# Attention of an audio tower: three of the twelve fp16 remainders move from VectorE to GpSimd

## The chip, the cores and the metric

The kernel runs on the 8 cores of one Trainium2 chip. No core talks to another: each computes its own stretch of tokens with the same program. The metric is the device time of the slowest core, in microseconds (us).

Engine names in the rows: PE is TensorE's matmul stream and PEld its weight loads, DVE is VectorE, ACT is ScalarE, POOL is GpSimd, SP is SyncE. SBUF is the on-chip memory, PSUM the eight accumulator banks that matmuls write. L1671 is line 1671 of the kernel.

## The reference

Seven convolutions with layer norms and gelu turn audio into tokens; then come one attention block and one mixture of experts. The change lies inside the attention, whose part of the reference is, cut down:

```python
qkv = (xb @ w_qkv.T).reshape(B, N, 3, H, hd).transpose(2, 0, 3, 1, 4)
q, k, v = qkv[0], qkv[1], qkv[2]
# token 0 of each sequence: ordinary attention
attn0 = softmax(einsum('bhqd,bhkd->bhqk', q[:, :, :1], k) * scale)
out0 = einsum('bhqk,bhkd->bhqd', attn0, v)
# all other tokens: values attend to values, both normed
vn = v / maximum(norm(v), EPS)
attn_vv = softmax(einsum('bhqd,bhkd->bhqk', vn[:, :, 1:], vn) * scale)
out_vv = einsum('bhqk,bhkd->bhqd', attn_vv, v)
out = concatenate([out0, out_vv], axis=2) @ w_proj.T + b_proj
h = h + out
```

There are 12 heads of 16 channels. The attention of the kernel runs over the batch (8 sequences) at one position: a core holds 48 positions of 8 sequences, 384 tokens, as three groups of 128.

## The kernel before

**Numbers in two halves.** Matmuls run in fp16. A value x of fp32 is given as a high half (x rounded to fp16) and a low half (x minus the high half, in fp16), and a product is the sum of three matmuls. So each softmax weight, exp(score/4), is needed as a high and a low half, both in SBUF (`P[0]` and `P[1]`, named weights_turned_high and weights_turned_low in the trace).

**The twelve units.** The value-value scores of a core are cut into twelve units (`UNITS_VV`): group, half of the heads, part of the heads; each holds three heads, a tile of 128 x 336. Units go through the engines in this order.

- TensorE, `vv_scores(n)`, L1495: three matmuls write unit n's scores to PSUM bank `VV_BANKS[n % 4]`. From unit 4 on it first waits until the bank's former unit, n - 4, has its low half (semaphore `p_low`).
- ScalarE, L1670: exp of the scores, written as fp16 to the high half (for units 5 and 9, `VV_VECTOR`, this isn't done). L1671: the same exp in fp32, written back over the scores in the bank (semaphore `ex`).
- VectorE, `split_unit(n)`: for units 5 and 9 a copy from the bank to the high half (L1839); for every unit the low half, L1841, bank minus high half (semaphore `p_low`). It reads the bank, and only VectorE and ScalarE do that here.

**The query part**, for the first token of each sequence, runs between the units, at places written out by hand:

```python
QS_AT, QD_AT, QX_AT = (3, 4), (3, 4), (4, 5)
QT_AT, QW_AT, QL_AT = (7, 8, 9), 8, 8
```

Behind units 3 and 4 TensorE makes the two query score tiles (`QS_AT`). Behind its work on units 3 and 4 VectorE takes their maximum (L1853) and subtracts it (L1854, `query_softmax`, `QD_AT`). Behind its work on units 4 and 5 ScalarE takes their exponential (L1675, `QX_AT`), in place in SBUF. Behind units 7, 8 and 9 TensorE turns them, one group at a time (L1503 and L1504, `query_weights_turn`, `QT_AT`; it waits for both exponentials). Behind unit 8 ScalarE copies the three turned groups to the high halves (L1680, `QW_AT`) and VectorE subtracts for their low halves (L1846, `query_weights_low`, `QL_AT`).

**What comes next.** `mix(g)` (L1512 to L1514) multiplies the weights of group g with the values: 36 matmuls per group. Before mix(0) TensorE waits for 4 low halves of units and for all three low halves of the query part; before mix(1) for 8, before mix(2) for 12. VectorE divides each by its sum (L1861, L1862, `mixed_over_sum`), TensorE turns the result (L1533, L1534) and multiplies it with the output projection (L1541 to L1546). Then come a layer norm (L1894 to L1899), the gate and nine experts (matmuls L1582 to L1586 and L1604 to L1608).

GpSimd's queue in this part of the program: it prepares constants and splits the values into halves (L1983, L1987, L1990, the last of which raises `v_split`, for which mix(0) waits), and then has nothing until the low halves of the nine experts' hidden tiles (L1993), one after another.

Of the kernel before, what the change touches and what calls it, by code (L numbers as in the profile page):

```python
# [11 lines left out]
ACT = mybir.ActivationFunctionType  # L12
ALU = mybir.AluOpType
# [1212 lines left out]
GPOS = POS_PAD // GROUPS  # L1226
TOK = BATCH * GPOS
# [18 lines left out]
VT_SCALAR = ((0, 2), (1, 2))  # L1246


QS_AT, QD_AT, QX_AT = (3, 4), (3, 4), (4, 5)
QT_AT, QW_AT, QL_AT = (7, 8, 9), 8, 8  # L1250
OVER_AT = 11
AGAIN_AT = (4, 6, 7)
# [8 lines left out]
NORMED_BANKS = ((0, 1), (2, 3))  # L1261

VV_VECTOR = (5, 9)
FAR = float(2.0 ** 100)
EXPERTS, INTER = 8, 128
NFE = EXPERTS + 1
# [3 lines left out]
def out_banks(n):  # L1270
# [2 lines left out]

TOKEN_SIGNALS = ("z_low z_v z_a tiny y6 t6 e6 h6 fl_in fl_t fl_e z pj h0 r2 padded qkv v_s k_s q_s mask vn_f vn vn_h vn_r v_split p_high p_high_a p_low kt kt_s qt qb vt vt_s vv ex "
                 "s0 s0in ex0 p0t p0_high p0_low av o ot ot_s ot_l op xn yt yh yl gate sig f1 f3 silu gated hid_high hid_low fo acc square v_raw vt_v").split()


def tokens_part(nc, keep, wt, out, S, link, out_left):  # L1280
# [3 lines left out]
    with ctx:  # L1284
        def sb(name, shape, dt=f32):
            return ctx.enter_context(nc.sbuf_tensor(name, shape, dt))
# [28 lines left out]
        m0 = sb("query_max", [128, 2, GROUPS])  # L1315
        S0 = sb("query_scores", [128, 2, NTOK])
        P = [sb(f"weights_turned_{name}", [TOK, GROUPS, HEADS, TOK], f16) for name in ("high", "low")]
        RZ = sb("one_over_sum", [TOK, GROUPS, HEADS])
        O = sb("mixed", [TOK, GROUPS, D])
        XH = sb("mixed_turned_high", [128, NTOK], f16)  # L1320
# [25 lines left out]
        def high_weights_count(n):  # L1346

            return sum((u in VV_VECTOR) == (n in VV_VECTOR) for u in range(n + 1))

        def unit_scores(n):  # L1350
            return B[VV_BANKS[n % len(VV_BANKS)]][:, 0:NTOK].rearrange("p (c q) -> p c q", c=CHUNKS)[:, :, GPOS:]
# [22 lines left out]
        def _(pe):  # L1374
# [108 lines left out]
            def vv_scores(n):  # L1483

                g, half, third = UNITS_VV[n]
                bank = VV_BANKS[n % len(VV_BANKS)]
                rows = slice(VSLOT * half, VSLOT * (half + 1))
                if n < len(VV_BANKS):
                    pe.wait_ge(S["vt_v"], 4)
                    pe.wait_ge(S["vt_s"], 2 if n >= 2 else 1)  # L1490
                else:
                    pe.wait_ge(S["p_low"], n - len(VV_BANKS) + 1)
                for k in range(3):
                    c = 3 * third + k
                    last = nc.tensor.matmul(B[bank][:, k * TOK:(k + 1) * TOK], VT[0][rows, c, g_cols(g)], VT[1][rows, c, g_cols(g)],  # L1495
                                            start=True, stop=True)
                last.then_inc(S["vv"], 1)
# [7 lines left out]

            def mix(g):
                pe.wait_ge(S["v_split"], 2)
                pe.wait_ge(S["p_low"], CHUNK * (g + 1))
                pe.wait_ge(S["p0_low"], GROUPS)
                for h in range(HEADS):  # L1510
                    o = B[MIX_BANKS[g]][:, h * (HD + 1):(h + 1) * (HD + 1)]
                    nc.tensor.matmul(o, P[0][:, g, h, :], vhl[:, 0, g, h, :], start=True, stop=False)  # L1512
                    nc.tensor.matmul(o, P[0][:, g, h, :], vhl[:, 1, g, h, :], start=False, stop=False)
                    last = nc.tensor.matmul(o, P[1][:, g, h, :], vhl[:, 0, g, h, :], start=False, stop=True)  # L1514
                last.then_inc(S["av"], 1)
# [104 lines left out]
        def _(act):  # L1620
# [46 lines left out]
            for n in range(len(UNITS_VV)):  # L1667
                act.wait_ge(S["vv"], n + 1)
                if n not in VV_VECTOR:
                    A(unit_weights(0, n), unit_scores(n), ACT.Exp, scale=0.25).then_inc(S["p_high_a"], 1)  # L1670
                A(unit_scores(n), unit_scores(n), ACT.Exp, scale=0.25).then_inc(S["ex"], 1)  # L1671
                for k, rows in enumerate((128, 64)):
                    if n == QX_AT[k]:
                        act.wait_ge(S["s0in"], k + 1)
                        A(S0[0:rows, k, :], S0[0:rows, k, :], ACT.Exp, scale=0.25).then_inc(S["ex0"], 1)  # L1675
                if n == QW_AT:

                    for g in range(GROUPS):
                        act.wait_ge(S["p0t"], max(g + 1, 2))
                        A(P[0][:, g, :, 0:GPOS], query_weights_turned(g), ACT.Copy).then_inc(S["p0_high"], 1)  # L1680
# [26 lines left out]
        def _(dve):  # L1707
# [155 lines left out]
                                RZ[:, g, :].unsqueeze(2).to_broadcast([TOK, HEADS, HD]), ALU.mult).then_inc(S["o"], 1)  # L1863

            for n in range(len(UNITS_VV)):
                split_unit(n)
                if n == OVER_AT:
                    mixed_over_sum(0)
                for k in range(2):
                    if n == QD_AT[k]:  # L1870
                        query_softmax(k)
                if n == QL_AT:
                    for g in range(GROUPS):
                        query_weights_low(g)
# [89 lines left out]
        @block.gpsimd  # L1964
        def _(pool):

            nc.gpsimd.memset(K[:], 0.0).then_inc(S["padded"], 1)
            nc.gpsimd.memset(V[:], 1.0).then_inc(S["padded"], 1)
            nc.gpsimd.memset(Q[:], 0.0).then_inc(S["padded"], 1)

            pool.wait_ge(S["tiny"], 1)
            for k in range(2):
                nc.gpsimd.tensor_tensor(VN[k][:].rearrange("p g h d -> p (g h) d")[:, :, 3 * HD:],
                                        wt["near_v"][:, k * GPOS:(k + 1) * GPOS].unsqueeze(1).to_broadcast([TOK, GROUPS * HEADS, GPOS]),
                                        no_bias[:].unsqueeze(1).to_broadcast([TOK, GROUPS * HEADS, GPOS]), ALU.add).then_inc(S["mask"], 1)

            flat = V[:].rearrange("p g h d -> p (g h d)")
            halves_v = vhl[:].rearrange("p k g h d -> p k (g h d)")
            pool.wait_ge(S["v_raw"], 2)
            pool.wait_ge(S["r2"], 1)  # L1980
            pool.wait_ge(S["padded"], 2)
            pool.wait_ge(S["vn_r"], 1)
            nc.gpsimd.tensor_tensor(V[:, :, :, 0:HD], raw[:].rearrange("p g (h d) -> p g h d", h=HEADS),  # L1983
                                    r2[:, 0:GROUPS].unsqueeze(2).unsqueeze(3).to_broadcast([TOK, GROUPS, HEADS, HD]), ALU.mult)\
                .then_inc(S["v_s"], 1)
            pool.wait_ge(S["v_s"], 1)
            nc.gpsimd.tensor_tensor(halves_v[:, 0, :], flat, no_bias[:].to_broadcast([TOK, GROUPS * HEADS * (HD + 1)]), ALU.add)\  # L1987
                .then_inc(S["v_split"], 1)
            pool.wait_ge(S["v_split"], 1)
            nc.gpsimd.tensor_tensor(halves_v[:, 1, :], flat, halves_v[:, 0, :], ALU.subtract).then_inc(S["v_split"], 1)  # L1990
            for n in range(NFE):
                pool.wait_ge(S["hid_high"], n + 1)
                nc.gpsimd.tensor_tensor(UL[:, n, :], U[n % 2][:], UH[:, n, :], ALU.subtract).then_inc(S["hid_low"], 1)  # L1993
# [128 lines left out]
```

## Time and profile before

| | us |
|---|---|
| three runs shown | 262.06, 262.78, 285.87 |
| their median | 262.78 |
| the profiled execution, its own time | 262.55 |
| its span on the slowest core (core 3), first to last instruction | 260.8 |
| spans of the 8 cores | 256.6 to 260.8 |
| busy on core 3: PE, DVE, ACT, POOL | 239.0, 208.8, 157.3, 140.9 |

The time of an execution is the span of its slowest core and some 1.75 us around it. All times of instructions are of core 3, counted from its first instruction. The attention stretch that the change touches lies between about 211.9 and 224.9 us.

### The profile page before, as it was taken

How to read it: one execution, taken by the hardware profiler on the slowest of the kernel's cores; microseconds unless marked ns; L12 is line 12 of the kernel's file. 1: busy time of each engine (PE TensorE's matmuls, PEld its weight loads, DVE VectorE, ACT ScalarE, POOL GpSimd, SP SyncE). 2: the span in 40 equal slices, each digit the busy share in tenths (PEclk: the TensorE clock that was granted, in tenths of full speed). 3: DMA queues.
4: the chain of work that ended last, by engine and by line, in shares of the span. 5: the costliest groups of instructions: out<-in, count | busy, mean ns of one | idle time of the engine just before them, and what ended most of it. 6: DMA issues, size and time to landing. Idle time of an engine off the chain costs nothing. (4 is left out here: it accounts for less than half of the span.)

```text
span 260.8 us, 7089 instructions; the slowest of 8 cores (256.6 to 260.8 us)
## 1 busy us (share of the span) xinstructions
PE 239.0 (92%) x2664; PEld 183.9 (71%) x2664; DVE 208.8 (80%) x722; ACT 157.3 (60%) x297; POOL 140.9 (54%) x164
## 2 busy tenths in 40 slices
PE   6999998999899999999998989899998996969994
PEld 2465967996898989899978987555354674836673
DVE  2586889999898998899875998966568968877975
ACT  2108689299668949877895763657112697625440
POOL 1513579659948857886886754293770050003351
PEclk9555899999999999999999999999999999599999
DMA  5601131014013103001700000000000000000001
GB/s 107 172 13 34 33 113 36 21 47 122 5 39 101 49 21 112 2 3 40 209 3 4 4 3 0 3 1 0 0 3 0 3 1 1 4 3 0 0 3 47
DMA packets 7555, 8.87 MB, mean 34 GB/s; under 512 B 1909, under 2 KB 6208, under 8 KB 7520
## 3 DMA queue, kind: packets, MB, share of 16 engines
q1 hardware_dynamic: 7326, 8.25, 11.2%
q8 instruction: 21, 0.34, 0.5%
q10 hardware_dynamic: 194, 0.16, 0.4%
q14 instruction: 14, 0.11, 0.1%
HBM read 6.76 MB, written 0.29 MB: 27 GB/s over the span
## 5 line engine op out<-in xcount | busy, mean ns | idle before, releaser
L441 POOL TENSOR_TENSOR act<-gelu,act 128x512 f16<-128x512 f32 (+2 forms) x91 | 94.9, 1050 | 46.3 <-ACT act L405 35.4
L613 PE MATMUL Y<-conv_w_high,act 128*128 128x128 f16 x1104 | 105.4, 221 | 4.1 <-POOL act L441 3.6
L613 PE MATMUL Y<-conv_w_low,act 128*128 128x128 f16 x552 | 97.3, 221 | 0.0
L613 PEld LDWEIGHTS Y<-conv_w_high,act 128*128 128x128 f16 x1104 | 88.5, 99 | 8.3 <-POOL act L441 5.7
L1084 ACT ACTIVATE gelu<-E,ident_and_gains,gain_scaled 128x512 f32<-128x512 f32 (+2 forms) x91 | 68.4, 759 | 41.8 <-PE E L657 22.0
L613 PEld LDWEIGHTS Y<-conv_w_low,act 128*128 128x128 f16 x552 | 54.6, 99 | 4.5 <-issue 0.9
L405 ACT ACTIVATE act<-gelu 128x512 f16<-128x512 f32 (+2 forms) x81 | 48.9, 610 | 0.8 <-POOL act L433 0.5
L872 DVE BATCH_NORM_STATS2 stats<-Y 128x6 f32<-128x256 f32 x96 | 36.4, 419 | 6.8 <-PE Y L613 6.5
L888 DVE TENSOR_TENSOR scaled<-Y,rsqrt_g 128x512 f32<-128x512 f32 (+3 forms) x49 | 30.6, 658 | 0.8
L635 PE MATMUL E<-ident_and_gains,scaled 128*128 128x128 f32 x186 | 28.7, 276 | 2.7 <-DVE scaled L888 2.3
L1993 POOL TENSOR_TENSOR hidden_low<-hidden,hidden_high 128x384 f16<-128x384 f32 x9 | 8.4, 931 | 35.4 <-ACT hidden_high L1704 35.4
L635 PEld LDWEIGHTS E<-ident_and_gains,scaled 128*128 128x128 f32 x186 | 20.5, 141 | 7.2 <-DVE scaled L888 4.7
L657 PE MATMUL E<-windows_stacked,w_stacked 120*128 120x512 f16 x44 | 17.2, 392 | 0.7 <-ACT gelu L1084 0.7
L663 PE MATMUL Y<-conv_w_high 128*128 128x512 f16 (+1 forms) x64 | 14.7, 369 | 0.0
L1084 ACT ACTIVATE E<-E,ident_and_gains,gain_scaled 128x512 f32<-128x512 f32 (+2 forms) x9 | 5.1, 596 | 11.8 <-PE E L635 11.8
L1378 PE MATMUL bank<-conv_w_high 128*128 128x512 f16 x46 | 11.1, 384 | 0.0
L1704 ACT ACTIVATE hidden_high<-hidden 128x384 f16<-128x384 f32 x9 | 4.7, 523 | 9.6 <-DVE hidden L1908 9.6
L663 PEld LDWEIGHTS Y<-conv_w_high 128*128 128x128 f16 x64 | 6.1, 99 | 5.7 <-issue 0.5
L1983 POOL TENSOR_TENSOR values_and_one<-values_as_they_come,attn_scale 128x576 f32<-128x576 f32 x1 | 1.1, 1146 | 14.9 <-DVE values_normed_halves L1831 14.9
L530 PE MATMUL Y<-idle_work 128*128 128x512 f16 x17 | 7.6, 579 | 1.2 <-DVE idle_work L809 1.2
L1917 DVE SCALAR_TENSOR_TENSOR resid<-bank,cw,resid 128x192 f32<-128x192 f32 x24 | 8.4, 411 | 0.2
L1841 DVE TENSOR_TENSOR weights_turned_low<-bank,weights_turned_high 128x336 f16<-128x336 f32 x12 | 5.9, 505 | 2.6 <-ACT bank L1671 2.6
(420 smaller groups left out, 441.7 us busy)
## 6 DMA issues: line engine op xcount, KB each, us to landing
windows_stacked<-windows_high_low SPq DMA_DIRECT2D x33, 40.0 KB
raw<-in_w SPq DMA_DIRECT2D x6, 192.0 KB, 2.8
raw<-in_w SPq DMA_DIRECT2D x12, 96.0 KB, 2.7
windows<-in_x SPq DMA_DIRECT2D x22, 40.0 KB
raw<-in_w SPq DMA_DIRECT2D x3, 288.0 KB, 3.5
conv_w<-in_wconv SPq DMA_DIRECT2D x1, 640.0 KB, 6.0
conv_w<-in_wconv SPq DMA_DIRECT2D x2, 192.0 KB, 3.9
w_qkv<-in_wqkv SPq DMA_DIRECT2D x1, 288.0 KB
```

What stands on the lines that cost most here:

```text
L405: ins = nc.scalar.activation(dst, src, ACT.Copy)
L441: ins = ops.tensor_tensor(act_cols(layer, 1, col, cols, s), gelu_place(u, n)[:, c:c + cols], act_cols(layer, 0, col, cols, s), ALU.subtract)
L613: last = nc.tensor.matmul(Y[YPAIR[g]][:, n, :], src[:, part, c:c + 255:2], wt_part[:, w + tap, :], start=(k == 0), stop=(k == 3 * taps - 1))
L635: last = nc.tensor.transpose(E[bank_of(u, n)][:, t * 128:t * 128 + 128], T[YPAIR[g]][:, place, :], ident[:])
L657: nc.tensor.matmul(E[bank_of(u, n)][:], W0P[:, c % 4, :], S[:, c // 4, :], start=True, stop=True)\
L663: nc.tensor.matmul(dst, WH[:, 0, :], WH[:, 0:tiles, :].rearrange("p t c -> p (t c)"), start=True, stop=True)
L872: made = nc.vector.bn_stats(stats[:, p, :], pair)
L888: nc.vector.tensor_tensor(T[YPAIR[g]][:, p, :], Y[YPAIR[g]][:, p, :], group_root[g][5][:, p].unsqueeze(2).to_broadcast([128, len(places), ...
L1084: ins = nc.scalar.activation(gelu_place(u, n)[:, c:c + cols], E[bank_of(u, n)][:, c:c + cols], ACT.Gelu, scale=gain_s[:, layer:layer + 1], ...
L1378: nc.tensor.matmul(B[7][:], WH[:, 0, :], WH[:, 0:COLS // CH, :].rearrange("p t c -> p (t c)"), start=True, stop=True)
L1917: ins = v.scalar_tensor_tensor(h0[:, g, :], pair(out_banks(n), g), cw[:, g, e:e + 1], h0[:, g, :], ALU.mult, ALU.add)
L1993: nc.gpsimd.tensor_tensor(UL[:, n, :], U[n % 2][:], UH[:, n, :], ALU.subtract).then_inc(S["hid_low"], 1)
```

## The change

Three of the twelve units (4, 6 and 8, `VV_POOL`) get a tile of their own in SBUF (`EX`), into which ScalarE writes their fp32 exponentials instead of back into the bank; GpSimd computes their low halves from there, and VectorE leaves them out. TensorE's waits follow: a bank whose former unit was 4 or 6 is free once its exponentials are taken, and mix(1) and mix(2) wait for GpSimd's low halves too (a new semaphore `p_low_pool`). `QX_AT` goes from (4, 5) to (5, 6): each query exponential on ScalarE comes one unit later.

```diff
-QS_AT, QD_AT, QX_AT = (3, 4), (3, 4), (4, 5)
+QS_AT, QD_AT, QX_AT = (3, 4), (3, 4), (5, 6)
...
+VV_POOL = (4, 6, 8)
...
+        EX = [sb(f"weights_of_unit{n}", [TOK, CHUNKS, TOK - GPOS]) for n in VV_POOL]
...
+        def pool_lows(n):
+            return sum(u in VV_POOL for u in range(n + 1))
+        def vector_lows(n):
+            return n + 1 - pool_lows(n)
...
             def vv_scores(n):
...
-                    pe.wait_ge(S["p_low"], n - len(VV_BANKS) + 1)
+                    before = n - len(VV_BANKS)
+                    if before in VV_POOL:
+                        pe.wait_ge(S["ex"], before + 1)
+                    else:
+                        pe.wait_ge(S["p_low"], vector_lows(before))
...
             def mix(g):
                 pe.wait_ge(S["v_split"], 2)
-                pe.wait_ge(S["p_low"], CHUNK * (g + 1))
+                pe.wait_ge(S["p_low"], vector_lows(CHUNK * (g + 1) - 1))
+                if pool_lows(CHUNK * (g + 1) - 1):
+                    pe.wait_ge(S["p_low_pool"], pool_lows(CHUNK * (g + 1) - 1))
                 pe.wait_ge(S["p0_low"], GROUPS)
...
-                A(unit_scores(n), unit_scores(n), ACT.Exp, scale=0.25).then_inc(S["ex"], 1)
+                kept = EX[VV_POOL.index(n)][:] if n in VV_POOL else unit_scores(n)
+                A(kept, unit_scores(n), ACT.Exp, scale=0.25).then_inc(S["ex"], 1)
...
             for n in range(len(UNITS_VV)):
-                split_unit(n)
+                if n not in VV_POOL:
+                    split_unit(n)
...
+            for k, n in enumerate(VV_POOL):
+                pool.wait_ge(S["p_high_a"], high_weights_count(n))
+                pool.wait_ge(S["ex"], n + 1)
+                nc.gpsimd.tensor_tensor(unit_weights(1, n), EX[k][:], unit_weights(0, n), ALU.subtract).then_inc(S["p_low_pool"], 1)
             for n in range(NFE):
                 pool.wait_ge(S["hid_high"], n + 1)
```

## Rows read from the trace of the kernel before

**Rows 1.** The page: its first line, and TensorE's granted clock in 40 slices of 6.52 us.

```profile
span 260.8 us, 7089 instructions; the slowest of 8 cores (256.6 to 260.8 us)
...
PEclk9555899999999999999999999999999999599999
```

**Rows 2.** The chain of waits that ended last, in the attention: start us, us on the chain.

```profile
217.90 0.52 ACT query_scores L1675
...
221.04 0.85 DVE weights_turned_low L1846 x3
```

**Rows 3.** Timeline of ACT: start us, us, engine, line, operation, idle before it.

```profile
215.05 0.48 ACT L1671 ACTIVATE bank<-bank 128x336 f32<-128x336 f32 x1
216.45 0.52 ACT L1675 ACTIVATE query_scores<-query_scores 128x384 f32<-128x384 f32 x1 [0.92 <-DVE query_scores L1854]
...
217.90 0.52 ACT L1675 ACTIVATE query_scores<-query_scores 64x384 f32<-64x384 f32 x1 [0.59 <-DVE query_scores L1854]
218.33 0.43 ACT L1670 ACTIVATE weights_turned_high<-bank 128x336 f16<-128x336 f32 x1
...
220.06 0.44 ACT L1671 ACTIVATE bank<-bank 128x336 f32<-128x336 f32 x1
220.43 0.74 ACT L1680 ACTIVATE weights_turned_high<-bank 128x192 f16<-128x192 f32 x3
...
222.46 0.46 ACT L1671 ACTIVATE bank<-bank 128x336 f32<-128x336 f32 x1
```

**Rows 4.** Timeline of DVE.

```profile
215.86 0.56 DVE L1854 TENSOR_TENSOR query_scores<-bank,query_max 128x384 f32<-128x384 f32 x1
216.33 0.50 DVE L1841 TENSOR_TENSOR weights_turned_low<-bank,weights_turned_high 128x336 f16<-128x336 f32 x1
216.75 0.54 DVE L1853 TENSOR_REDUCE query_max<-bank 64x3 f32<-64x384 f32 x1
217.32 0.55 DVE L1854 TENSOR_TENSOR query_scores<-bank,query_max 64x384 f32<-64x384 f32 x1
...
220.99 0.89 DVE L1846 TENSOR_TENSOR weights_turned_low<-bank,weights_turned_high 128x192 f16<-128x192 f32 x3
...
222.33 1.34 DVE L1841 TENSOR_TENSOR weights_turned_low<-bank,weights_turned_high 128x336 f16<-128x336 f32 x3
```

**Rows 5.** Timeline of PE, and all of L1512 (ns min/median/max, first and last start).

```profile
215.75 0.35 PE L1495 MATMUL bank<-values_turned 64*128 64x128 f16 x6
...
218.48 0.33 PE L1503 MATMUL bank<-ident_and_gains,query_scores 128*128 128x128 f32 x1 [1.08 <-ACT query_scores L1675]
...
218.85 0.33 PE L1495 MATMUL bank<-values_turned 64*128 64x128 f16 x3
...
222.03 0.17 PE L1512 MATMUL bank<-values_high_low,weights_turned_high 128*128 128x17 f16 x1 [1.29 <-DVE weights_turned_low L1846]
...
L1512 PE MATMUL bank<-values_high_low,weights_turned_high x36: 170/175/179, 222.0 to 224.8; 128*128 128x17 f16 x36
```

**Rows 6.** Timeline of POOL: the first of the experts' low halves, and the idle time before it.

```profile
238.44 0.91 POOL L1993 TENSOR_TENSOR hidden_low<-hidden,hidden_high 128x384 f16<-128x384 f32 x1 [25.55 <-ACT hidden_high L1704]
```

**Rows 7.** DVE beside GpSimd: timeline at 240 us, and the copies of L1834 (ns min/median/max).

```profile
239.96 0.36 DVE L1930 TENSOR_TENSOR ranks_equal<-ranks_equal,w_earlier 128x192 f32<-128x192 f32 x1
240.02 1.07 POOL L1993 TENSOR_TENSOR hidden_low<-hidden,hidden_high 128x384 f16<-128x384 f32 x1 [0.67 <-ACT hidden_high L1704]
...
240.35 0.95 DVE L1931 TENSOR_TENSOR ranks_above<-ranks_above,ranks_equal 128x192 f32<-128x192 f32 x1
...
L1834 DVE COPY values_turned<-bank x4: 547/552/558, 209.4 to 210.9; 128x768 f16<-128x768 f16 x4
```

**Rows 8.** Clock (number behind POOL's) in one stretch, and two matmuls on the chain of waits.

```profile
222.30:229.10 6.80, 6.80 (x125) 5.78 (x122) 5.24 (x17) 3.39 (x10) 0.00 (x0) 0.50 0.02 5
...
226.44 0.16 PE bank L1541
...
245.76 0.16 PE bank L1582
```

More of the change, by code:

```diff
@@ L1272, in out_banks @@
     return (1, 3) if n == NFE - 1 else ((4, 5), (6, 7))[n % 2]
-TOKEN_SIGNALS = ("z_low z_v z_a tiny y6 t6 e6 h6 fl_in fl_t fl_e z pj h0 r2 padded qkv v_s k_s q_s mask vn_f vn vn_h vn_r v_split p_high p_high_a p_low kt kt_s qt qb vt vt_s vv ex "
+TOKEN_SIGNALS = ("z_low z_v z_a tiny y6 t6 e6 h6 fl_in fl_t fl_e z pj h0 r2 padded qkv v_s k_s q_s mask vn_f vn vn_h vn_r v_split p_high p_high_a p_low p_low_pool kt kt_s qt qb vt vt_s vv ex "
                  "s0 s0in ex0 p0t p0_high p0_low av o ot ot_s ot_l op xn yt yh yl gate sig f1 f3 silu gated hid_high hid_low fo acc square v_raw vt_v").split()
```

## The prediction

> **What bounds the kernel now.** I read the page first, for the span and the clock; then the chain of waits that ended last, for the engines that carry the attention; then the timelines of ScalarE, VectorE and TensorE, for what each step waited for; then GpSimd's and the clock. The slowest core's span is 260.8 us [rows 1]. The profiled execution took 262.55 us, so 1.75 us lie around the span. The sum below is made against 262.55; the median of the runs shown is 262.78, 0.23 more.
>
> In the attention no one engine is full. The chain runs over the second query exponential on ScalarE at 217.90 and ends in the three query low halves on VectorE [rows 2], behind which mix(0) starts. From there to the end TensorE and the norm follow without a gap that a unit could fill. So what counts is one moment: when the three L1846 on VectorE end (220.99 + 0.89 = 221.88 [rows 4]). mix(0) started 0.15 later, at 222.03 [rows 5].
>
> ScalarE had nothing left of units 0 to 4 after 215.53, and then stood idle twice for VectorE, 0.92 and 0.59 us, each time for a query tile less its maximum [rows 3]. VectorE was late there, because unit 4's low half (216.33) stands between the two query tiles [rows 4]. These two idle times are what the change can win.
>
> **The change, step by step.** I put the new order together with the spacings of the rows (start to start), not the durations, since neighbours overlap by some 0.1 us.
>
> *VectorE up to the second query tile.* The first subtraction stays at 215.86 and ends at 216.42. Unit 4's low half is gone, so the second maximum takes its place at 216.33, and the second subtraction follows 0.57 later (216.75 to 217.32 before), at 216.90, and ends at 217.45. It was 217.87 [rows 4].
>
> *ScalarE.* Unit 5's exponential no longer stands behind a query exponential. It waits for unit 5's scores: TensorE's six matmuls for units 5 and 6 start at 215.75 [rows 5]; with a unit's 0.33 us that is 216.07. Before it was 216.45 + 0.43 = 216.88 (218.33 less 217.90 is 0.43 [rows 3]). Next in the queue is the first query exponential, whose input is there at 216.42: it starts at 216.45 as before. It is followed by unit 6's two exponentials at 216.88 and 217.21, and the second query exponential at 217.58 (its input is there at 217.45). So it comes only 0.32 earlier than the 217.90 of before [rows 3], but unit 6's pair, 0.70 us, already lies behind it instead of before it. Unit 7's pair comes at 218.01 and 218.34.
>
> *TensorE, and a new tight place.* The query turn waits for the second query exponential (217.58 + 0.52 = 218.10) and starts 0.06 later as before, at 218.16. Unit 8's scores stand behind it in TensorE's queue, 0.37 later (218.48 to 218.85 [rows 5]), and end at 218.53 + 0.33 = 218.86. ScalarE would be ready for unit 8 at 218.71; it starts at 218.90. This takes 0.19 of the gain away. Unit 8's fp32 exponential is at 219.25, the three copies of the query part at 219.62. They were at 220.43 [rows 3]: 0.81 earlier.
>
> *VectorE at the end.* Unit 8's low half no longer stands before the query low halves. These need the second copy, which ends about 0.53 after the first starts: 220.15. So the first L1846 starts at 220.18, not 220.99, and the last ends at 221.07: 0.81 earlier [rows 4]. ScalarE's last exponential starts at 221.65 instead of 222.46 [rows 3], VectorE's last low half starts at 222.36 and ends 0.8 earlier than the 223.67 of before [rows 4], at 222.87. mix(0) starts at 221.07 + 0.15 = 221.22 and mix(2), with 72 matmuls before it at 26.5 ns (the first and last of 36 triples are 2.8 us apart [rows 5]), at 223.13. The cover for the last low half is thus 0.26 us; should the last unit be later than that, mix(2) waits for just the excess.
>
> *GpSimd.* It adds three instructions. A 128x384 remainder takes 0.91 us there [rows 6], 1.07 at most [rows 7]; a 336-wide one is estimated at 0.91 x 336/384 = 0.80, with bounds 0.5 (VectorE's own price for the tile [rows 4]) and 1.07. They start when their exponentials end: 215.56, 217.69 and 219.73, and end by 216.4, 218.5 and 220.5 (220.8 at the upper bound). GpSimd stands idle for the 25.55 us before 238.44, so from 212.89 on, and behind the three in its queue are only the experts' low halves [rows 6]. The new wait is TensorE's: mix(1) at about 222.2 needs units 4 and 6, mix(2) needs unit 8. Behind it stand the rest of the mix, the turns and the projection; the cover is 2.3 us or more. So GpSimd's slowness costs nothing: the price is taken as 0, with 0 at both bounds of the duration.
>
> *Exponentials into SBUF.* No row shows exactly this form. The fp16 one to SBUF (L1670) takes 0.43 where the one to the bank (L1671) takes 0.44, and the query exponential within SBUF takes 0.52 for 384 columns [rows 3]. Bounds: 0 and 0.07 per unit, of which units 6 and 8 lie on the path: 0 to 0.14. I take 0, by the nearer row.
>
> *Waits of TensorE for banks.* Units 8 and 10 now wait for an exponential of units 4 and 6 (over by 217.7), unit 9 for unit 5's low half (over by about 218.4: VectorE copies at 217.4 and subtracts 0.53 later) and unit 11 for unit 7's (218.34 + 0.45 + 0.5 = 219.3): none is later than TensorE, which the turns hold. 0.
>
> *Sum.* -0.81 us on the path of core 3. The same program with the same waits runs on all cores, so the slowest core stays the slowest. 262.55 - 0.81 = 261.74; I say 261.8, some hundredths given back for the bounds above.
>
> **A rule that speaks against it.** A DVE instruction can be held up by GpSimd: L1931, with both inputs in SBUF, took 0.95 us beside a GpSimd remainder where L1930, of the same size, took 0.36, and the GpSimd instruction itself 1.07 instead of 0.91 [rows 7]. The four copies of L1834, which read PSUM, ran between 209.4 and 211.5 beside GpSimd's splits of the values and took 547 to 558 ns, all alike [rows 7]. In the attention every VectorE instruction between 215 and 224 us reads PSUM, and at most one input is in SBUF. So I expect the second kind and take 0.
>
> The Trainium skill has a rule on it (SBUF — State Buffer, "Who interferes with whom"): the two engines share one pair of ports as an exclusive lock, but a VectorE instruction with at most one SBUF input, outside the two-port modes, doesn't contend. By that rule, with which both rows agree, the price is 0. The skill (GPSIMD Engine Reference, "Engine selection") also says to keep elementwise work off GpSimd, about twice as slow for two inputs; the trace agrees in the ratio (0.80 by my estimate to 0.50), but the 2.3 us of cover take it. By that rule alone one would forecast a loss.
>
> **The rivals.**
>
> *The clock stays high.* TensorE's clock is at 0.50, its 1.2 GHz level, from 222.3 to 229.1, after standing idle for 1.08 us before the turns and 1.29 us before mix(0) [rows 5, 8]. At that level a projection matmul of 192 columns takes 0.16 us, as much as one of 384 columns in the experts at 2.4 GHz [rows 8]. The change cuts the two idle times to some 0.76 and 0.9. If that keeps the clock up, 15 projection matmuls take 0.08 less each: -1.2 more, 260.5. Against it: idle time stays, and the mix itself is thin work (17 columns per matmul).
>
> *The clock falls elsewhere.* The experts run wholly at 2.4 GHz (the last slices of the row [rows 1]). If the earlier start made a low stretch of 6.8 us [rows 8] fall on them, they would lose half of it: +3.4 - 0.8 = +2.6, 265.1. It decides as soon as over 1.6 us of low clock lies on the experts. Against it: the pause before them, the norm, keeps its length, and only its place moves by 0.8.
>
> *The shared port after all.* This ends on the slower side. If GpSimd's remainders hold up VectorE's PSUM readers as they held L1931: the first (215.56 to 216.4) catches the first query subtraction due at 215.86, 0.5 us; the second catches unit 5's low half, off the path; the third catches the first L1846, 0.4 us, all on the path. With 1.07 instead of 0.82 each, both grow by 0.25: 0.9 to 1.4 against the gain of 0.81. So +0.1 to +0.6, up to 263.1. It decides where the two add up to over 0.81.
>
> *Half of it only.* On a core whose clock falls before the query turn, TensorE's turn and unit 8's scores take longer, and they are on the path now. Turn and scores are 0.37 + 0.33 us at full clock; half as long again, with the 0.14 of the SBUF bound, gives 0.5 back: -0.3, 262.2. For it: the slowest core of another execution may be such a one. Against: core 3 had 9 tenths in that slice, 215.2 to 221.7 [rows 1].
>
> *The change doesn't do what it says.* If TensorE held unit 5's scores back, or ScalarE didn't idle on other cores, nothing would come: 262.5. The idle times are caused by the written order, so this is small.
>
> **How the numbers follow.** Chances: the forecast 0.58, the clock stays high 0.12, half only 0.14, port 0.06, clock on the experts 0.04, no effect 0.06. The runs shown near the median differ by 0.7 us among themselves, which is as much as the gain. Range: 260.4 (the high clock) to 263.2 (the port, or no effect with the spread of runs). About 2% (5.3 us) is what a measurement of this kernel can tell from no change; no case reaches it, so I leave 0.01 for faster and 0.03 for slower, the latter for a longer low clock than any case here, and 0.96 for within 2%.
>
> **What would show it.** Right: the ScalarE idle times of 0.92 and 0.59 us gone or under 0.1 (one of about 0.5 before unit 5 and one of 0.2 before unit 8 in their place); L1675 at about 217.6 for the second, L1846 and mix(0) 0.8 earlier counted from the last value of the attention's scale (L1738); three GpSimd instructions of 0.7 to 1.1 us at 215.6, 217.7 and 219.7; VectorE's durations unchanged beside them. Wrong: TensorE waiting for GpSimd before mix(1) or mix(2); an L1854 or L1846 of about 1 us; the low clock starting or ending elsewhere than between mix(0) and the norm.

## The result, and the profile after

The changed kernel takes 261.57 us (median of 20 runs, 259.98 to 262.47), the kernel before 262.75 in the same runs. Four of the 20 runs of the kernel before took 277 to 286 us, a slower state that the ratios here leave out. The ratio is 0.9961, with a 95% interval of 0.9946 to 0.9975: 1.0 us faster, 0.7 to 1.4. That is under the 2% bound, and clear of zero. The forecast was 261.8.

In the profiled execution core 0 is the slowest. The last value of the attention's scale, from which times are counted below, is written at almost the same time on core 3 of the kernel before (first row) and on core 0 of the changed kernel (second row):

```profile
205.81 0.16 DVE L1738 SCALAR_TENSOR_TENSOR attn_scale<-bank,t_rsqrt 128x4 f32<-128x4 f32 x1
205.76 0.16 DVE L1754 SCALAR_TENSOR_TENSOR attn_scale<-bank,t_rsqrt 128x4 f32<-128x4 f32 x1
```

So the rows of core 0 can be laid beside those shown of before, 0.05 us apart. ScalarE, with start us, us, line, operation and idle time before it:

```profile
215.98 0.43 ACT L1687 ACTIVATE bank<-bank 128x336 f32<-128x336 f32 x1 [0.51 <-PE bank L1508]
216.40 0.52 ACT L1691 ACTIVATE query_scores<-query_scores 128x384 f32<-128x384 f32 x1
216.82 0.43 ACT L1685 ACTIVATE weights_turned_high<-bank 128x336 f16<-128x336 f32 x1
217.16 0.44 ACT L1687 ACTIVATE weights_of_unit<-bank 128x336 f32<-128x336 f32 x1
217.49 0.51 ACT L1691 ACTIVATE query_scores<-query_scores 64x384 f32<-64x384 f32 x1
...
218.79 0.45 ACT L1685 ACTIVATE weights_turned_high<-bank 128x336 f16<-128x336 f32 x1
219.14 0.44 ACT L1687 ACTIVATE weights_of_unit<-bank 128x336 f32<-128x336 f32 x1
219.47 0.79 ACT L1696 ACTIVATE weights_turned_high<-bank 128x192 f16<-128x192 f32 x3
```

The two idle times for VectorE, 0.92 and 0.59 us [rows 3], are gone. In their place are the two that were forecast: 0.51 before unit 5, for TensorE, and a short one before unit 8 (the exponential before it started at 218.23; unit 8 is at 218.79). The query copies are at 219.47, where they were at 220.43 [rows 3].

One spacing differs from before. Behind an fp32 exponential that goes to SBUF the next instruction starts 0.33 us later (217.16 to 217.49, 219.14 to 219.47); behind one that goes back to the bank it is 0.37 (220.06 to 220.43 [rows 3]).

VectorE, GpSimd and TensorE:

```profile
216.85 0.55 DVE L1870 TENSOR_TENSOR query_scores<-bank,query_max 64x384 f32<-64x384 f32 x1
...
220.06 0.89 DVE L1862 TENSOR_TENSOR weights_turned_low<-bank,weights_turned_high 128x192 f16<-128x192 f32 x3 [0.85 <-ACT weights_turned_high L1696]
```

```profile
215.61 0.82 POOL L2011 TENSOR_TENSOR weights_turned_low<-weights_of_unit,weights_turned_high 128x336 f16<-128x336 f32 x1 [2.76 <-ACT weights_of_unit L1687]
217.74 0.82 POOL L2011 TENSOR_TENSOR weights_turned_low<-weights_of_unit,weights_turned_high 128x336 f16<-128x336 f32 x1 [1.31 <-ACT weights_of_unit L1687]
219.72 0.82 POOL L2011 TENSOR_TENSOR weights_turned_low<-weights_of_unit,weights_turned_high 128x336 f16<-128x336 f32 x1 [1.16 <-ACT weights_of_unit L1687]
```

```profile
218.05 0.33 PE L1516 MATMUL bank<-ident_and_gains,query_scores 128*128 128x128 f32 x1 [0.80 <-ACT query_scores L1691]
...
218.43 0.33 PE L1508 MATMUL bank<-values_turned 64*128 64x128 f16 x3
...
221.09 0.17 PE L1527 MATMUL bank<-values_high_low,weights_turned_high 128*128 128x17 f16 x1 [1.18 <-DVE weights_turned_low L1862]
```

The query's low halves start at 220.06 instead of 220.99 [rows 4], and mix(0) at 221.09 instead of 222.03 [rows 5]. Less the 0.05 us between the two executions, mix(0) comes 0.88 us earlier from the scale (15.34 us behind it instead of 16.21); that is the change's. GpSimd's three are done by 220.54. mix(0) waited for VectorE's L1862, and GpSimd ends none of TensorE's waits there.

The clock (the number behind POOL's) in three stretches of core 0, and in two of core 4:

```profile
215.20:222.20 7.00, 5.03 (x86) 3.56 (x85) 5.67 (x14) 6.35 (x19) 2.47 (x3) 1.00 0.01 2
222.20:229.10 6.90, 6.90 (x95) 5.21 (x92) 5.30 (x18) 2.60 (x8) 0.00 (x0) 0.51 0.02 5
229.10:255.00 25.90, 23.93 (x192) 16.13 (x191) 20.80 (x66) 11.61 (x26) 7.70 (x9) 1.00 0.00 1
```

```profile
221.80:225.20 3.40, 3.40 (x59) 2.64 (x56) 2.58 (x10) 2.03 (x8) 0.00 (x0) 0.50 0.00 0
225.20:228.60 3.40, 2.50 (x18) 1.23 (x15) 3.03 (x14) 0.00 (x0) 0.00 (x0) 1.00 0.03 5
```

Core 0 has the same 6.8 us at 1.2 GHz over mix and projection as before [rows 8]. It starts at 222.3, when 1.2 us of the mix are through. Cores 1 and 4 are back at 2.4 GHz after 3.4 us and start the experts 0.5 us earlier than the others. From the scale to the last instruction core 3 took 54.94 us before and core 0 takes 53.89, so 1.05 less: 0.88 up to mix(0), 0.05 more within the mix, and 0.1 more in the last 5 us of the experts.

### The profile page after: what moved, and what is told of

Read it like the earlier page. It is cut to its first block and busy times, and to the rows that moved or that the text cites. A ratio compares the mean times of both kernels' runs of the same rounds, so it can differ in the third digit from the quotient of the medians.

```text
span 259.6 us, 7091 instructions; the slowest of 8 cores (256.2 to 259.6 us)
## 1 busy us (share of the span) xinstructions
PE 240.1 (92%) x2664; PEld 184.1 (71%) x2664; DVE 207.4 (80%) x719; ACT 157.4 (61%) x297; POOL 143.5 (55%) x167
## 5 line engine op out<-in xcount | busy, mean ns | idle before, releaser
L888 DVE TENSOR_TENSOR scaled<-Y,rsqrt_g 128x512 f32<-128x512 f32 (+3 forms) x49 | 30.6, 658 | 0.8
L635 PE MATMUL E<-ident_and_gains,scaled 128*128 128x128 f32 x186 | 28.7, 276 | 2.6 <-DVE scaled L888 2.2
L530 PE MATMUL Y<-idle_work 128*128 128x512 f16 x17 | 8.4, 631 | 1.2 <-DVE idle_work L809 1.2
L1387 PEld LDWEIGHTS bank<-conv_w_high 128*128 128x128 f16 x46 | 4.7, 103 | 4.5 <-issue 0.8
```

Of the source, the lines that this page charges most:

```text
L530: nc.tensor.matmul(Y[0][:, 0:4, :].rearrange("p t c -> p (t c)"), idle[:, 0:128], idle[:], start=True, stop=True)
L635: last = nc.tensor.transpose(E[bank_of(u, n)][:, t * 128:t * 128 + 128], T[YPAIR[g]][:, place, :], ident[:])
L888: nc.vector.tensor_tensor(T[YPAIR[g]][:, p, :], Y[YPAIR[g]][:, p, :], group_root[g][5][:, p].unsqueeze(2).to_broadcast([128, len(places), ...
L1387: nc.tensor.matmul(B[7][:], WH[:, 0, :], WH[:, 0:COLS // CH, :].rearrange("p t c -> p (t c)"), start=True, stop=True)
```

## The experiments

The measure is the time from the attention's scale to the first matmul of mix(0), and to the first of the experts, in each profile. Up to mix(0) it is the same on all cores of a kernel within 0.02 us, unless a core's clock fell some 5 us ahead of the scale or in the attention; up to the experts it also depends on where the low clock lies. "Most cores" in the table leaves such cores out. The time of a whole run spreads by more than such an edit moves.

| kernel | mix(0), most cores | experts, most cores | ratio to before (95% interval) |
|---|---|---|---|
| before | 16.21 | 29.2 | 1 |
| changed | 15.34 | 28.2 | 0.9961 (0.9946 to 0.9975) |
| e1: only the query order | 15.72 | 28.7 | 0.9986 (0.9967 to 1.0004) |
| e2: only GpSimd | 15.72 | 28.7 | 0.9981 (0.9963 to 0.9999) |
| e4: unit 4 alone on GpSimd | 15.38 | 28.3 | 0.9959 (0.9939 to 0.9979) |
| e5: all on VectorE, units 4, 6 and 8 from SBUF | 15.71 | 28.7 | 0.9993 (0.9973 to 1.0013) |
| e6: GpSimd four times | 15.33 | 30.1 to 30.6 | 1.0044 (1.0025 to 1.0063) |
| e7: unit 8's scores first | 15.09 | 28.0 | 0.9951 (0.9934 to 0.9968) |
| e8: gaps filled | 15.34 | 27.4 | 0.9936 (0.9914 to 0.9958) |
| e9, e10: GpSimd beside VectorE | 15.73 | 28.7 | one run each |
| e11: e7 and e8 | 15.10 | 27.2 | 0.9938 (0.9916 to 0.9960) |

### Which part carries the gain

All edits are against the changed kernel.

e1, the query order alone:

```diff
-VV_POOL = (4, 6, 8)
+VV_POOL = ()
```

> All units' low halves stay on VectorE; only the two query exponentials come one unit later on ScalarE. Theory (two causes that add up: the order on ScalarE, and unit 4's low half off VectorE): VectorE's second query tile stays where it was before the change, so ScalarE idles 0.3 us before its exponential instead of 0.6 and has unit 6's pair behind it. mix(0) starts about 0.5 us earlier than in the kernel before, counted from the attention's scale (15.7 to 15.8 us instead of 16.2; the changed kernel has 15.3). Rival (the GpSimd part carries all of it): mix(0) stays at 16.2. Rival (the order alone carries all of it): 15.3. Time: 0.5 us under the kernel before, ratio 0.998.

Measured: 15.72 on seven of the eight cores. ScalarE's idle time before the second query exponential is 0.25 us:

```profile
218.04 0.52 ACT L1691 ACTIVATE query_scores<-query_scores 64x384 f32<-64x384 f32 x1 [0.25 <-DVE query_scores L1870]
...
220.96 0.33 ACT L1696 ACTIVATE weights_turned_high<-bank 128x192 f16<-128x192 f32 x1 [0.29 <-PE bank L1517]
```

These rows are of the slowest core of this profile, whose clock fell at 13.2 us from the scale, behind the first of the three query turns: its third copy waits 0.29 us for TensorE's last turn, and its mix(0) is at 15.88. This is the rival "half of it only" at work, at 0.16 us.

e2, GpSimd alone:

```diff
-QS_AT, QD_AT, QX_AT = (3, 4), (3, 4), (5, 6)
+QS_AT, QD_AT, QX_AT = (3, 4), (3, 4), (4, 5)
```

> Units 4, 6 and 8 on GpSimd as in the changed kernel, but the query exponentials stay where they were before (behind units 4 and 5). Theory: the second query tile is 0.42 us earlier, and with the cheaper exponentials into SBUF mix(0) starts 0.45 to 0.5 us earlier, at 15.7 to 15.8 us from the attention's scale. Rival (order alone carries all): stays at 16.2. Rival (GpSimd alone carries all): 15.3. Time: ratio 0.998.

Measured: 15.72. ScalarE idles 0.93 and 0.18 us here:

```profile
215.82 0.52 ACT L1691 ACTIVATE query_scores<-query_scores 128x384 f32<-128x384 f32 x1 [0.93 <-DVE query_scores L1870]
216.25 0.43 ACT L1687 ACTIVATE bank<-bank 128x336 f32<-128x336 f32 x1
216.86 0.52 ACT L1691 ACTIVATE query_scores<-query_scores 64x384 f32<-64x384 f32 x1 [0.18 <-DVE query_scores L1870]
```

So each part alone brings 0.49 us, and the two together 0.88, 0.1 less than their sum. The order fills most of the first idle time with unit 5, and the earlier query tile takes away most of the second. Both rivals, that one of the parts carries all, fall. In whole runs neither part alone stands clear: the interval of e1 includes 1, and that of e2 ends at 0.9999.

e4, unit 4 alone:

```diff
-VV_POOL = (4, 6, 8)
+VV_POOL = (4,)
```

> Only unit 4 goes to GpSimd; units 6 and 8 stay on VectorE; the query order is that of the changed kernel. Theory (what counts is that unit 4's low half no longer stands between the two query tiles): nearly the whole gain, mix(0) at 15.35 to 15.5 us from the attention's scale; unit 8's low half ends just before the query low halves can start. Rival (each of the three low halves taken off VectorE brings its share of the 0.4 us beyond the order alone): 15.6 or later. Time: ratio 0.9965 to 0.997.

Measured: 15.38, 0.04 us behind the change with three units, and a ratio that can't be told from it. VectorE's low half of unit 8 is back in its queue and costs almost nothing:

```profile
219.94 0.51 DVE L1857 TENSOR_TENSOR weights_turned_low<-bank,weights_turned_high 128x336 f16<-128x336 f32 x1 [0.41 <-ACT bank L1687]
220.40 0.89 DVE L1862 TENSOR_TENSOR weights_turned_low<-bank,weights_turned_high 128x192 f16<-128x192 f32 x3
```

It fits into the time in which VectorE would wait for ScalarE's copies (0.85 us of idle time in the changed kernel). Two of the three units that the change moves are moved for nearly nothing.

ScalarE shows where the 0.04 us come from. Units 6 and 8 write their fp32 exponentials back to the bank here, and the next instruction starts 0.37 us behind unit 6's and 0.36 behind unit 8's, instead of 0.33. Unit 6:

```profile
217.45 0.44 ACT L1687 ACTIVATE bank<-bank 128x336 f32<-128x336 f32 x1
217.82 0.50 ACT L1691 ACTIVATE query_scores<-query_scores 64x384 f32<-64x384 f32 x1
```

From the scale, the second query exponential is at 11.77 us (11.73 in the changed kernel), the copies at 13.78 (13.71), the query low halves at 14.35 (14.30) and mix(0) at 15.38 (15.34). So the shorter spacing of unit 6 arrives at mix(0), and most of that of unit 8 is lost behind the copies.

e5, the same tiles in SBUF, but VectorE subtracts:

```diff
 # split_unit(n), now for all twelve units
+kept = EX[VV_POOL.index(n)][:] if n in VV_POOL else unit_scores(n)
-v.tensor_tensor(unit_weights(1, n), unit_scores(n), unit_weights(0, n), ALU.subtract)
+v.tensor_tensor(unit_weights(1, n), kept, unit_weights(0, n), ALU.subtract)
```

> The exponentials of units 4, 6 and 8 go to SBUF and free the banks as in the changed kernel, and the query order is the changed one, but VectorE computes all low halves, from SBUF (both inputs in SBUF). Theory (VectorE's place in the queue matters, not the banks): as with the order alone, mix(0) at 15.7 to 15.8 us from the attention's scale, less at most 0.1 for the cheaper exponentials. Rival (banks that come free earlier bring the gain): 15.3. Time: ratio 0.998.

Measured: 15.71 on five cores, as with the order alone, and 15.77 to 15.92 on the other three, whose clock fell before the turns were through. The banks that come free earlier bring nothing. What counts is VectorE's queue ahead of the second query tile.

### Is GpSimd's slowness covered

e6, three idle remainders ahead of each real one:

```diff
+for j in range(3):
+    nc.gpsimd.tensor_tensor(spare_low[:, 3 * k + j], EX[k][:], unit_weights(0, n), ALU.subtract)
 nc.gpsimd.tensor_tensor(unit_weights(1, n), EX[k][:], unit_weights(0, n), ALU.subtract).then_inc(S["p_low_pool"], 1)
```

> The changed kernel, with each of GpSimd's three remainders preceded by three more of the same, into spare tiles that nobody reads. GpSimd then works from about 9.8 us after the attention's scale almost without a pause, and at 0.82 us each its real results for units 4, 6 and 8 land at about 13.1, 16.4 and 19.7 us. Theory (GpSimd's slowness was covered, and the cover is as counted): mix(0) stays at 15.3, mix(1) is due at 16.3 and waits about 0.1 us for unit 6, mix(2) is due at 17.2 and waits until 19.7: all behind it 2.4 us later than in the changed kernel, about 264.0, ratio 1.005. Port rival: VectorE's instructions beside GpSimd grow beyond 0.56 us and mix(0) itself is 0.5 us or more later. By the theory every VectorE duration up to mix(0) stays.

Measured: mix(0) stays at 15.33; the last matmul of the mix comes 2.3 us later than in the changed kernel, as expected, though the wait of 0.1 us at mix(1) wasn't there. GpSimd's last result, and TensorE's longest wait between 211 and 230 us (us in total, times, longest):

```profile
222.28 0.82 POOL L2014 TENSOR_TENSOR weights_turned_low<-weights_of_unit,weights_turned_high 128x336 f16<-128x336 f32 x1
```

```profile
PE bank L1528 <- POOL weights_turned_low L2014: 2.0, 1, 2.0
```

The cover was as counted: at this pace the third result lands at 223.10, 3.9 us after mix(0) starts (219.2), and makes TensorE wait 2.0 us; at the change's own pace it lands ahead of mix(0). VectorE's instructions beside a GpSimd that never pauses keep their times, 0.49 to 0.56 us each up to mix(0), and so do GpSimd's, 0.81 to 0.83. All these VectorE instructions read PSUM.

e9 and e10 look for what the rival "the shared port after all" supposes. In both VectorE takes units 4, 6 and 8 from SBUF as in e5, both inputs in SBUF. GpSimd computes remainders into spare tiles, one behind each unit (e9) or four (e10):

```diff
+for j in range(4):      # e9: one
+    nc.gpsimd.tensor_tensor(spare_low[:, 4 * k + j], EX[k][:], unit_weights(0, n), ALU.subtract)
-nc.gpsimd.tensor_tensor(unit_weights(1, n), EX[k][:], unit_weights(0, n), ALU.subtract).then_inc(S["p_low_pool"], 1)
```

> As the run in which VectorE computes the low halves of units 4, 6 and 8 from SBUF, but GpSimd computes the same three remainders at the same time, into spare tiles. Theory (the two engines hold each other up only where VectorE reads two operands from SBUF): VectorE's low halves of units 4, 6 and 8, 0.5 to 0.75 us alone, take up to 0.8 us longer beside GpSimd, and mix(0) comes 0.3 to 1.0 us later than that run's 15.7; the other units' low halves, read from PSUM, stay at 0.51 us. Rival (no hold-up at all with these forms): all as in that run.

Measured: this expectation failed. VectorE's three low halves from SBUF took 0.50 to 0.52, and mix(0) is at 15.73 instead of e5's 15.71. They hardly met GpSimd: in the one long meeting VectorE had begun 0.11 us ahead, and it was GpSimd that took 1.07 instead of 0.82. VectorE first, then GpSimd:

```profile
219.80 0.51 DVE L1859 TENSOR_TENSOR weights_turned_low<-weights_of_unit,weights_turned_high 128x336 f16<-128x336 f32 x1 [0.38 <-ACT weights_of_unit L1688]
```

```profile
219.91 1.07 POOL L2012 TENSOR_TENSOR spare_low<-weights_of_unit,weights_turned_high 128x336 f16<-128x336 f32 x1 [1.56 <-ACT weights_of_unit L1688]
```

> VectorE computes the low halves of units 4, 6 and 8 from SBUF, and GpSimd computes twelve remainders from the same tiles into spare ones, four behind each of these units, so that it is at work almost without a pause from 9.8 us after the attention's scale. The run before, with three, had GpSimd start only after VectorE or end before it. Theory (who comes second waits for the other, and only where VectorE reads two operands from SBUF): VectorE's low halves of units 4, 6 and 8 that start while GpSimd works take 0.7 to 1.3 us instead of 0.5 (or GpSimd's next takes 1.07 to 1.3 instead of 0.8), mix(0) comes 0.2 to 1.0 us later than 15.7; those read from PSUM stay at 0.51. Rival (no hold-up with this form): all at 0.5, mix(0) at 15.7.

Measured, VectorE and then three of GpSimd's twelve:

```profile
217.62 0.68 DVE L1859 TENSOR_TENSOR weights_turned_low<-weights_of_unit,weights_turned_high 128x336 f16<-128x336 f32 x1
218.22 0.49 DVE L1859 TENSOR_TENSOR weights_turned_low<-bank,weights_turned_high 128x336 f16<-128x336 f32 x1
218.92 0.51 DVE L1859 TENSOR_TENSOR weights_turned_low<-weights_of_unit,weights_turned_high 128x336 f16<-128x336 f32 x1 [0.20 <-ACT weights_of_unit L1688]
```

```profile
217.12 0.82 POOL L2013 TENSOR_TENSOR spare_low<-weights_of_unit,weights_turned_high 128x336 f16<-128x336 f32 x1
217.90 1.08 POOL L2013 TENSOR_TENSOR spare_low<-weights_of_unit,weights_turned_high 128x336 f16<-128x336 f32 x1
218.94 1.16 POOL L2013 TENSOR_TENSOR spare_low<-weights_of_unit,weights_turned_high 128x336 f16<-128x336 f32 x1
```

One of VectorE's three reads from SBUF took 0.68 us instead of 0.50, a little under the 0.7 to 1.3 expected; the low halves from the bank stayed at 0.49 to 0.51. Of GpSimd's twelve, the three that began while such a read was under way took 1.08 to 1.16, and the other nine 0.81 to 0.82. mix(0) stayed at 15.73, not 0.2 or more later as expected.

In each of these meetings the engine that began second paid, and it paid the time by which the two overlap, less some 0.15 us. VectorE began at 217.62 beside a GpSimd instruction that ended at 217.94: 0.32 of overlap, 0.18 longer. GpSimd began at 217.90 beside a VectorE instruction that ended at 218.30: 0.40 of overlap, 0.26 longer; at 218.94 it was 0.49 and 0.34, and in e9 at 219.91 0.40 and 0.25. L1931 of the kernel before fits too: 0.74 of overlap (240.35 to 241.09), 0.59 longer [rows 7]. So the 0.2 us of VectorE is no ceiling: it came when GpSimd's instruction had little left. An estimate from these numbers for a VectorE read from SBUF that starts right behind GpSimd's is 0.82 - 0.15, some 0.7 us.

Where VectorE reads PSUM, nothing was held up, in e6 or here. The Trainium skill's rule (SBUF — State Buffer, "Who interferes with whom") draws the line at the same place: two inputs in SBUF contend with a GpSimd instruction that reads SBUF, at most one doesn't. The change stays on the safe side of it: its VectorE instructions beside GpSimd all read PSUM.

### What is left: TensorE's order and its clock

e7, unit 8's scores ahead of the first query turn:

```diff
-QT_AT, QW_AT, QL_AT = (7, 8, 9), 8, 8
+QT_AT, QW_AT, QL_AT = (8, 8, 9), 8, 8
...
-                if n in QT_AT:
-                    query_weights_turn(QT_AT.index(n))
+                for g in range(GROUPS):
+                    if n == QT_AT[g]:
+                        query_weights_turn(g)
```

> The changed kernel, with TensorE's first query turn placed behind unit 8's scores instead of ahead of them (and the second right behind the first). Theory (the 0.2 us that ScalarE waits before unit 8 is TensorE's order): the wait goes, the copies and mix(0) come 0.15 to 0.2 us earlier than in the changed kernel, 15.1 to 15.15 us from the attention's scale. Rival (the copies wait for the turns, not for unit 8): stays at 15.3. Time: 0.2 us less, ratio about 0.995 of the kernel before, which the runs alone can't tell from the changed kernel.

Measured: 15.09. On ScalarE unit 8 now follows without a gap (218.40 to 218.77 is the usual 0.37), so the new tight place of the prediction was real and worth 0.2 us (0.19 forecast, 0.25 measured at mix(0)):

```profile
218.40 0.44 ACT L1688 ACTIVATE bank<-bank 128x336 f32<-128x336 f32 x1
218.77 0.44 ACT L1686 ACTIVATE weights_turned_high<-bank 128x336 f16<-128x336 f32 x1
```

The run's ratio can't be told from the changed kernel's; the profile can.

e8, matmuls that nobody reads in TensorE's two gaps, into free columns of a bank:

```diff
+            def fill(count):
+                for _ in range(count):
+                    nc.tensor.matmul(B[KEPT[1]][:, D:COLS], WH[:, 0, :], ..., start=False, stop=False)
...
+                if n == QT_AT[0]:
+                    fill(5)
                 if n in QT_AT:
...
+            fill(7)
             mix(0)
```

> The changed kernel, with 12 matmuls of 320 columns that nobody reads in the two gaps of TensorE (5 ahead of the first query turn, 7 ahead of mix(0)). Theory (the clock falls because TensorE stands idle in these gaps): no fall to 1.2 GHz at the mix, or one a step later and shorter; the projection matmuls follow each other at 0.08 us instead of 0.16, and the experts start 1.0 to 1.3 us earlier, at about 27 us from the attention's scale instead of 28.2; ratio 0.991 to 0.993. Rival (the mix itself, 108 matmuls of 17 columns, brings the fall): the low stretch still starts at 15 to 19 us and lasts 6.8 us, and the experts stay at 28.2 or come later.

Measured: on six of eight cores there is no low stretch in mix, projection or norm, and the experts start at 27.4; on the other two it comes at 18.5, lasts 3.4 us, and the experts start at 28.0. The clock of core 1 (no fall) and of core 0 (the short one):

```profile
218.00:221.00 3.00, 2.88 (x109) 2.71 (x108) 2.90 (x9) 2.71 (x6) 0.00 (x0) 1.00 0.01 3
221.00:224.00 3.00, 2.55 (x28) 1.60 (x25) 2.46 (x10) 1.19 (x6) 0.00 (x0) 1.00 0.02 5
```

```profile
220.60:224.00 3.40, 3.29 (x21) 2.64 (x19) 2.67 (x9) 1.20 (x6) 0.00 (x0) 0.50 0.02 5
```

So with TensorE's two gaps filled the fall at the mix goes away on six cores and is late and short on the other two; the mix itself, though thin, doesn't bring it on most cores. Which of the two gaps matters wasn't tried apart. Keeping the clock is worth 0.8 us, not the 1.0 to 1.3 expected, and the ratio stays above the 0.991 to 0.993 expected. The projection's first matmuls of the three groups show why: at 2.4 GHz 80 ns for each of five matmuls would set them 0.4 us apart, yet they are 0.70 and 0.64 apart, with VectorE's halves of the mixed result between them. Core 1, all engines:

```profile
222.18 0.25 PE L1563 MATMUL bank<-w_woa_high,mixed_turned_high 128*128 128x192 f16 x1
222.26 0.25 PE L1564 MATMUL bank<-w_woa_low,mixed_turned_high 128*128 128x192 f16 x1
222.29 0.28 DVE L1902 TENSOR_TENSOR mixed_turned_rest<-bank,mixed_turned_rest 64x128 f16<-64x128 f32 x1
...
222.63 0.26 PE L1566 MATMUL bank<-w_wob_low,mixed_turned_rest 128*128 128x192 f16 x1
...
222.88 0.25 PE L1563 MATMUL bank<-w_woa_high,mixed_turned_high 128*128 128x192 f16 x1
```

L1566 waits for VectorE's L1902 of its group (222.29 + 0.28 = 222.57). In the changed kernel, at 1.2 GHz, the same first matmuls are 0.94 and 0.81 us apart, the second of these just five matmuls of 0.16: there TensorE is the slower of the two, and at 2.4 GHz VectorE is.

e11 has both edits of e7 and e8, with the first fill ahead of unit 8's scores:

```diff
-                if n == QT_AT[0]:
+                if n == QT_AT[0] - 1:
                     fill(5)
```

> The changed kernel with both edits that helped: unit 8's scores ahead of the first query turn, and the 12 matmuls that nobody reads in TensorE's two gaps. Theory (the two gains add up: 0.2 us from the order, 0.8 us from the clock on the cores that keep it): mix(0) at 15.1 us from the attention's scale, the experts at about 27.2 us instead of 28.2 (46.2 in the last of their matmuls' column instead of 45.9 belongs to the order alone; 45.1 to the fill alone; 44.9 is expected here), ratio 0.990 to 0.993. Rival (the fills now delay the turn or mix(0), or the clock falls again for lack of the same phase): mix(0) at 15.3 or the experts at 28.

Measured: mix(0) at 15.10 and the experts at 27.2 on six cores, 27.8 on the two that had a short fall. The order's 0.2 and the fill's 0.8 add up in the profile: 28.2 to 27.2. The ratio, 0.9938, is like e8's and above the 0.990 to 0.993 expected; the runs can't resolve 0.2 us. e8 and e11 beat the kernel before by 0.6%; that they also beat the changed kernel shows in the places in the profile (0.8 and 1.0 us), while the intervals of the ratios, each against the kernel before, overlap.

## Why the prediction was right, and where it was off

*The path.* The steps came as written: the second query subtraction, the query exponential, the turn, unit 8's scores, the copies, the low halves, mix(0), each within 0.15 us of the time given for it, and always a little earlier, of which 0.05 is the distance of the two executions (217.49 for 217.58, 218.05 for 218.16, 219.47 for 219.62, 220.06 for 220.18, 221.09 for 221.22).

*The sum.* -0.81 was forecast, -0.88 measured at mix(0). The term that was mis-sized is the exponentials into SBUF: the price was put at 0 with bounds of 0 and +0.07 per unit, from durations. The spacing behind such an exponential is 0.04 us shorter than behind one to the bank. The bound should have reached below 0: durations (0.43 to 0.44) don't show it, start-to-start times do. e4, where units 6 and 8 are back in the bank, has mix(0) 0.04 us later, so that is what the term was worth; it also puts unit 8's low half back on VectorE, but the delay is there on ScalarE already. The other 0.03 is spread over several steps. That the run medians came out at 261.57 for a forecast of 261.8 is in part luck: the sum was made for one profiled execution, and it held nothing for what came behind mix(0).

*GpSimd.* 0.82 us each for an estimate of 0.80, and no cost; e6 bears out the 2.3 us of cover: counted from the scale, unit 8's result landed 4.5 us later there than in the changed kernel and made TensorE wait 2.0. Against VectorE's 0.51 the measured ratio is 1.6; the prediction says that the trace agrees with "about twice", which it does only roughly.

*Behind mix(0).* The prediction had nothing there; 0.17 us came. 0.05 of it lies within the mix: its 108 matmuls take 2.79 us from first to last start, 2.84 before, and 2.70 in e8, where the clock stays high, so it is likely that more of the mix is through before the clock falls. The experts start 0.93 earlier. The other 0.1 comes in the last 5 us, on every core, and wasn't taken apart.

*The rivals.* "The clock stays high" came true in part (cores 1 and 4, 3.4 us instead of 6.8) and not on the slowest core. Its price of 1.2 us was too high: e8 measured 0.8, since the term counted 15 matmuls at TensorE's pace and left out that VectorE's halves are next. "The clock falls elsewhere" didn't happen: the experts of core 0 run at 2.4 GHz, as the clock rows show. "The shared port" was priced at 0.4 to 0.5 us a meeting; it is nothing for reads from PSUM, and for reads from SBUF the overlap less 0.15. "Half of it only" costs 0.16 us in e1 and up to 0.2 in e5, not 0.5. It didn't appear in the changed kernel; there mix(0) is 0.1 and 0.2 us late on two cores, whose clock had been low for 3.4 us some 5 us ahead of the scale.

*A reason that the text gave too broadly.* It laid the gain to unit 4's low half, and it also let unit 8's missing low half take part before the query's. e4 shows that unit 8 could have stayed on VectorE.

## What to carry to other kernels

When an engine idles for a result, look at what stands in the queue ahead of the instruction that makes the result, and move that one; e4 got with one unit what the change got with three, but for 0.04 us. Moving work to a slower engine is free as long as its result is due later than it lands, and the cover can be measured by giving that engine more to do. Before moving work, look where the instructions beside it read: only those with both inputs in SBUF were held up here. For short instructions reckon with start-to-start times, not durations.

## What the runs showed of the hardware

- The early fall of TensorE's clock. In the kernels whose second query exponential starts 12.1 us after the scale (before, e1, e5, e9, e10) 14 of 40 profiled cores fell to 1.2 GHz before the turns were through, at 13.1 to 13.7 us, and stayed there for 10.2 us. In those where it starts at 11.7 to 11.9 (changed, e2, e4, e6, e7) none of 40 did, though the later fall, at 15.0 to 17.0 us, came in all of them. TensorE idles 1.1 to 1.2 us before the first turn in the former and 0.8 at most in the latter. No run changed this idle time alone, so that it is the cause isn't shown.
- Low stretches between the scale and the experts lasted 3.4, 6.8 or 10.2 us in these profiles.
- An fp32 exponential of 128x336 to SBUF lets the next ScalarE instruction start 0.04 us sooner than one back to its bank (0.33 and 0.37 us from start to start), with durations alike.
- A VectorE subtraction with both inputs in SBUF and a GpSimd one beside it: the one that starts second takes longer by their overlap less some 0.15 us (five meetings, overlaps of 0.32 to 0.74 us). With one input in PSUM there is no such cost.
